# Second layer norm's rows of blocks 1 to 3 on ScalarE, closing of blocks 0 to 2 on ScalarE and GpSimd, new unit order

## What was changed

The normalised rows of blocks 1 to 3 are written by ScalarE as an activation with a scale (the reciprocal deviation) and a bias, for which VectorE computes minus mean times reciprocal deviation. Blocks 0 to 2 are closed by a relu on ScalarE, out of PSUM, and an addition on GpSimd; block 3 is still closed by VectorE in one operation. TensorE waits for the relu's reading of the accumulator (`acc_read`) before it starts the next block in it. The order of units is new on all four engines. SyncE's stores wait for GpSimd's addition, the last one for VectorE.

```diff
--- before.py
+++ after.py
@@ -125,6 +125,7 @@
 QP = 2
 NUNIT = 4
 
+SHIFTED = (1, 2, 3,)
 WHOLE_W2 = [(3, 1)]
 
 
@@ -166,26 +167,25 @@
 
 ORDER = {
     "PE":
-        "warm7 t0 gb wc t1 t2 u0 t3 u1 u2 u3 y0 y1 z0 y3 z1 a0 y2 a1 X00 z2 X10 z3 a2 a3 X20 X30 X40 X41 X50 Et0 H41  "
-        "J41 X51 H51 Ex0 J51 Ew00 El0 Ew01 X60 X61 Eo0 Y61 Et1 H61 J61 X62 Y62 Ew02 Ex1 H62 El1 J62 Eq00 Eq01 Eq02  "
-        "Ew03 Eo1 X63 Ew10 Et2 Y64 X64 H64 J64 Ew11 Ew12 Y65 Ex2 X65 H65 J65 El2 Ew13 X66 Eq03 H66 Y66 J66 Ew20 Ew21  "
-        "Eo2 Et3 Eq10 Eq11 Eq12 Eq13 Ex3 Ew22 Ew23 El3 Eq20 Ew30 Ew31 Eo3 Eq21 Eq22 Eq23 Ew32 Ew33 Eq30 Eq31 Eq32  "
+        "warm7 t0 gb wc t1 t2 u0 u1 u2 y0 y1 t3 z0 y2 z1 a0 u3 a1 X00 y3 z2 X10 z3 a2 a3 X20 X30 X40 X41 X50 Et0 H41  "
+        "J41 X51 H51 Ex0 J51 El0 X60 Ew00 Ew01 Eo0 Y61 Et1 X61 H61 J61 Ew02 X62 Ex1 Y62 H62 El1 J62 Eq00 Eq01 Ew03  "
+        "Ew10 Eo1 X63 Eq02 Et2 Y64 X64 H64 J64 Ew11 Ew12 Y65 X65 H65 J65 Ex2 Ew13 X66 El2 Eq03 H66 Y66 J66 Ew20 Ew21  "
+        "Eo2 Et3 Eq10 Eq11 Eq12 Eq13 Ex3 Ew22 Ew23 El3 Ew30 Eq20 Eq21 Eo3 Ew31 Ew32 Eq22 Eq23 Ew33 Eq30 Eq31 Eq32  "
         "Eq33",
     "ACT":
-        "load table t0 gb wc t1 t2 t3 y0 adj y1 lw0 y3 a0 y2 a1 G00 ew0 G10 a2 T00 lw1 a3 T10 G20 G30 T20 T30 G40 F40  "
-        "T40 hb0 hb1 hb2 G50 F50 G41 T50 F41 eb T41 hb3 G51 F51 T51 ew1 ew2 ew3 G60 F60 T60 Eo0 lw2 Em00 G61 F61 T61  "
-        "Ex1 Em01 Em02 G62 F62 T62 Eo1 G63 F63 T63 Em03 Em10 G64 F64 T64 Ex2 Em11 G65 F65 T65 Em12 Em13 G66 F66 T66  "
-        "Eo2 Em20 Em21 Ex3 Em22 Em23 Eo3 Em30 Em31 Em32 Em33",
+        "load table t0 gb wc t1 t2 adj y0 t3 y1 lw0 a0 a1 y2 G00 y3 T00 ew0 G10 a2 lw1 a3 T10 G20 G30 T20 T30 G40 F40  "
+        "hb0 T40 hb1 hb2 hb3 G50 F50 G41 T50 F41 eb T41 G51 F51 T51 lw2 ew1 G60 F60 Eo0 T60 ew2 Em00 G61 F61 En1 T61  "
+        "ew3 Ex1 Em01 Em02 G62 F62 T62 Eo1 G63 F63 T63 Em03 Em10 G64 F64 T64 Em11 En2 G65 F65 Ex2 Em12 T65 Em13 Ef0  "
+        "G66 F66 T66 Eo2 Em20 Em21 En3 Ex3 Ef1 Em22 Em23 Eo3 Em30 Ef2 Em31 Em32 Em33",
     "DVE":
-        "ls0 ls1 u0 ls3 u1 ls2 u3 z0 u2 z1 a0 a1 eb0 eb1 z2 C00 z3 a2 C10 a3 K10 K00 C20 eb2 C30 K20 K30 C40 eb3 eb4  "
-        "K40 Es0 C50 I41 K50 C41 En0 K41 Ey0 I51 Ex0 C51 L41 K51 L51 Ep0 Eg0 Ec0 Er0 Eh0 C60 K60 Ek00 Ek01 Em00 Es1  "
-        "I61 C61 En1 K61 Ek02 Ex1 Em01 Em02 Ep1 Eg1 I62 Ec1 C62 Er1 Eh1 K62 L62 Ek03 C63 Ek10 K63 Em03 Es2 Em10 I64  "
-        "C64 En2 K64 Ek11 Ek12 Ex2 Em11 I65 C65 Ep2 Eg2 K65 Ec2 Ek13 Ef0 Em12 Em13 Er2 I66 C66 Eh2 K66 L66 Ek20 Es3  "
-        "Ek21 Em20 En3 Em21 Ef1 Ex3 Ek22 Ek23 Ep3 Eg3 Ec3 Er3 Eh3 Em22 Em23 Ek30 Ek31 Em30 Ef2 Ek32 Ek33 Em32 Em33  "
-        "Ef3",
+        "ls0 ls1 ls2 u0 u1 u2 ls3 z0 z1 a0 u3 a1 C00 z2 eb0 K00 z3 C10 a2 a3 K10 eb1 C20 C30 K20 eb2 K30 C40 eb3 K40  "
+        "Es0 C50 eb4 I41 K50 C41 En0 K41 Ey0 I51 Ex0 C51 L41 K51 L51 Ep0 Eg0 Ec0 Er0 Eh0 C60 Ek00 K60 Es1 Em00 Ek01  "
+        "I61 Ev1 C61 Ek02 K61 Ex1 Em01 Em02 Ep1 I62 Eg1 Ec1 C62 Er1 Eh1 K62 L62 Ek03 Ek10 C63 K63 Em03 Em10 Es2 I64  "
+        "C64 Ek11 K64 Ev2 Ek12 Em11 I65 C65 Ex2 Ek13 K65 Ep2 Em12 Eg2 Ec2 Em13 Er2 I66 Eh2 C66 K66 L66 Ek20 Es3 Ek21  "
+        "Ev3 Em20 Em21 Ex3 Ek22 Ek23 Ep3 Eg3 Ec3 Er3 Eh3 Em22 Em23 Ek30 Ek31 Em30 Ek32 Ek33 Em32 Em33 Ef3",
     "Pool":
-        "const0 lp1 lp0 lp3 gbias lp2 lw0a lw0b ew0a ew0b lw1a e10 e11 e12 e13 e20 hb0 e21 hb1 hb2 lw1b p0 e22 e23  "
-        "const1 hb3 e30 e31 lw2a ew1a ew1b p1 lw2b ew2a ew2b ew3a ew3b e4 p2 p3",
+        "const0 lp0 lp1 lp2 gbias lp3 lw0a lw0b ew0a ew0b e10 const1 e20 lw1a e11 e12 e13 hb0 lw1b hb1 hb2 hb3 p0 e21  "
+        "e22 ew1a e23 e30 e31 ew1b ew2a ew2b p1 ew3a lw2a lw2b e4 p2 ew3b f0 p3 f1 f2",
 }
 
 
@@ -267,6 +267,7 @@
         mv2 = sb("mv2", [P, TILES, 2])
         ve2 = sb("ve2", [P, TILES])
         rs2 = sb("rs2", [P, TILES])
+        shift2 = sb("shift2", [P, TILES])
         xn2 = sb("xn2", [P, TILES, P])
         xn2T_hi, xn2T_lo = hi_lo("xn2T", [P, TOK])
         logits, cand = sb("logits", [P, TILES, E]), sb("cand", [P, TILES, E])
@@ -310,10 +311,10 @@
 
         x2T_ready = sems("x2T_ready", NBLOCK)
         x2_ready, ln2_stat, ln2_moments, ln2_var, ln2_rstd = (sem(n) for n in ("x2_ready", "ln2_stat", "ln2_moments", "ln2_var", "ln2_rstd"))
-        xn2_ready, xn2T_ready, xn2T_hi_ready, xn2T_lo_ready = (sem(n) for n in ("xn2_ready", "xn2T_ready", "xn2T_hi_ready", "xn2T_lo_ready"))
+        shift2_ready, xn2_ready, xn2T_ready, xn2T_hi_ready, xn2T_lo_ready = (sem(n) for n in ("shift2_ready", "xn2_ready", "xn2T_ready", "xn2T_hi_ready", "xn2T_lo_ready"))
         logits_ready, pick_step, oh_ready, ohT_ps_ready, ohT_ready = (sem(n) for n in ("logits_ready", "pick_step", "oh_ready", "ohT_ps_ready", "ohT_ready"))
         mid_ready, mid_masked, hm_ready, hm_lo_ready, hm_used = (sem(n) for n in ("mid_ready", "mid_masked", "hm_ready", "hm_lo_ready", "hm_used"))
-        out_ready = sem("out_ready")
+        acc_read, out_ready, last_ready = sem("acc_read"), sem("out_ready"), sem("last_ready")
         stored = sem("stored")
 
         N_CONST = 3
@@ -415,7 +416,7 @@
                     sp.dma_start(ew_raw[r * E + t * P // HE:r * E + (t + 1) * P // HE, W2_AT:W2_AT + E * HE], w2_v[r, t]).then_inc(w2_loaded, 16)
 
             for k in range(NBLOCK):
-                sp.wait_ge(out_ready, k + 1)
+                sp.wait_ge(*((out_ready, k + 1) if k < NBLOCK - 1 else (last_ready, 1)))
                 sp.dma_start(out_d[:, cols(k)], out_sb[:, cols(k)]).then_inc(stored, 16)
             sp.wait_ge(stored, 16 * NBLOCK)
 
@@ -534,6 +535,10 @@
                     x2_final_p2(int(n))
                 elif kind == "e4":
                     x2_final_p3()
+                elif name[0] == "f":
+                    k = int(name[1])
+                    pool.wait_ge(acc_read, k + 1)
+                    nc.gpsimd.tensor_tensor(out_sb[:, cols(k)], out_sb[:, cols(k)], x2T[:, cols(k)], ALU.add).then_inc(out_ready, 1)
                 else:
                     k = int(name[1])
                     power(ve2, ln2_var, rs2, mv2, ln2_moments, k + 1, slice(tiles(k).start, tiles(k).stop), ln2_rstd)
@@ -782,7 +787,7 @@
                     o = acc_ps[:, 0:BLOCK]
                     if j == 0:
                         if k > 0:
-                            pe.wait_ge(out_ready, k)
+                            pe.wait_ge(acc_read, k)
                         pe.wait_ge(eb_cat_made, 3)
                         pe.wait_ge(ohT_ready, k + 1)
                         nc.tensor.matmul(o, eb_cat[:, 0:P], ohT[0:3 * E, cols(k)], start=True, stop=False)
@@ -905,12 +910,22 @@
                 nc.scalar.activation(tc[:, u, 0:N], cell[:, u, 0:N], ACT.Tanh).then_inc(tanh_ready[k], 1)
 
             def expert(kind, k, j=None):
-                if kind == "x":
+                if kind == "n":
+                    act.wait_ge(shift2_ready, SHIFTED.index(k) + 1)
+                    for n, j in enumerate(tiles(k)):
+                        last = nc.scalar.activation(xn2[:, j, :], misc_ps[:, n * P:n * P + P], ACT.Identity,
+                                                    bias=shift2[:, j:j + 1], scale=rs2[:, j:j + 1])
+                    last.then_inc(xn2_ready, 1)
+                elif kind == "x":
                     act.wait_ge(xn2T_ready, k + 1)
                     hi_of(xn2T_hi[:, cols(k)], misc_ps[:, 0:BLOCK]).then_inc(xn2T_hi_ready, 1)
                 elif kind == "o":
                     act.wait_ge(ohT_ps_ready, k + 1)
                     nc.scalar.copy(ohT[:, cols(k)], misc_ps[:, :].bitcast(BF16)[0:4 * E, 0:BLOCK]).then_inc(ohT_ready, 1)
+                elif kind == "f":
+                    act.wait_ge(hm_used, NUNIT * (k + 1))
+                    act.wait_ge(x2T_ready[k], X2T_PIECES[k])
+                    nc.scalar.activation(out_sb[:, cols(k)], acc_ps[:, 0:BLOCK], ACT.Relu).then_inc(acc_read, 1)
                 else:
 
                     i = k * NUNIT + j
@@ -1101,6 +1116,12 @@
                     dve.wait_ge(ln2_rstd, k + 1)
                     dve.wait_ge(ln2_moments, k + 1)
                     normalize(xn2, by_tile, mv2, rs2, rows).then_inc(xn2_ready, 1)
+                elif kind == "v":
+                    ts = slice(tiles(k).start, tiles(k).stop)
+                    dve.wait_ge(ln2_rstd, k + 1)
+                    dve.wait_ge(ln2_moments, k + 1)
+                    nc.vector.scalar_tensor_tensor(out=shift2[:, ts], in0=mv2[:, ts, 0], scalar=-1.0, in1=rs2[:, ts],
+                                                   op0=ALU.mult, op1=ALU.mult).then_inc(shift2_ready, 1)
                 elif kind == "y":
                     dve.wait_ge(xn2T_ready, k + 1)
                     nc.vector.tensor_copy(xn2T_hi[:, cols(k)], misc_ps[:, 0:BLOCK]).then_inc(xn2T_hi_ready, 1)
@@ -1130,7 +1151,7 @@
                     dve.wait_ge(hm_used, NUNIT * (k + 1))
                     dve.wait_ge(x2T_ready[k], X2T_PIECES[k])
```

(2 more changed lines are left out.)

## What the kernel has to compute

```python
def _layernorm(x, axis=-1, eps=1e-05):
    m = jnp.mean(x, axis=axis, keepdims=True)
    v = jnp.var(x, axis=axis, keepdims=True)
    return (x - m) / jnp.sqrt(v + eps)

def gnn(x, adj, Wg0, bg0, Wg1, bg1, Wih, Whh, bih, bhh):      # MAX_SKIP = 4
    h = relu(einsum('ts,bsh->bth', adj, x @ Wg0 + bg0))
    h = relu(einsum('ts,bsh->bth', adj, h @ Wg1 + bg1))
    for p in range(1, MAX_SKIP + 1):
        nw = Tv // p                                          # windows of p tokens
        wins = h[:, :nw * p, :].reshape(Bv * nw, p, Hd)
        last = _lstm_last(Wih[p - 1], Whh[p - 1], bih[p - 1], bhh[p - 1], wins)
        h = h.at[:, arange(nw) * p + (p - 1), :].set(last.reshape(Bv, nw, Hd))
    return h

def ffn(x, router_w, router_b, W1, b1, W2, b2):               # 32 experts, D 128, hidden 32
    logits = xf @ router_w.T + router_b
    idx = argmax(logits, axis=-1)
    h = relu(einsum('nd,ndh->nh', xf, W1[idx]) + b1[idx])
    out = relu(einsum('nh,nhd->nd', h, W2[idx]) + b2[idx])
    return out.reshape(x.shape)

x = x + gnn(_layernorm(x), adj, ...)                          # x: 32 x 256 x 128, f32
x = x + ffn(_layernorm(x), ...)
```

## Where the time went without the edit

| what | before |
|---|---|
| median of 3 runs, us | 88.9 (88.86 to 89.34) |
| profiled execution's own time, us | 89.32 |
| span of its slowest core (3), us | 87.5 (others from 86.0) |
| TensorE matmul busy, us | 80.8 (92%), 519 instructions |
| VectorE busy, us | 66.9 (76%), 193 |
| ScalarE busy, us | 52.7 (60%), 122 |
| GpSimd busy, us | 29.6 (34%), 72 |
| granted TensorE clock, mean | 1.00 |
| share of the chain that ended last | PE 72%, VectorE 8%, ScalarE 6%, DMA 5% |

### One profiled run, no edit

How to read it: one execution, slowest core, us unless ns; L and a number is a source line. 1 busy time by engine, 2 the same in 40 slices (tenths; PEclk the granted TensorE clock), 3 DMA queues, 4 the chain that set the end, 5 groups by cost and what they waited for, 6 DMA issues and landing times.

```text
span 87.5 us, 1703 instructions; the slowest of 8 cores (86.0 to 87.5 us)
## 1 busy us (share of the span) xinstructions
PE 80.8 (92%) x519; PEld 70.2 (80%) x519; DVE 66.9 (76%) x193; ACT 52.7 (60%) x122; POOL 29.6 (34%) x72
## 2 busy tenths in 40 slices
PE   5979899999999999789999999999999699999970
PEld 1549598998988877668796899899999499989960
DVE  1330973455876789978999997999999899999960
ACT  2435263699988995977839538766748343515410
POOL 6007474028357994405899032120000040000000
PEclk9999999999999999999999999999999999999999
DMA  1689998832110000000000000000001000100101
GB/s 37 111 281 220 250 286 258 304 119 72 48 45 7 4 0 0 0 0 0 0 7 0 0 0 0 0 0 0 7 4 60 0 0 7 60 0 0 60 0 60
DMA packets 4574, 5.05 MB, mean 58 GB/s; under 512 B 885, under 2 KB 3286, under 8 KB 4566
## 3 DMA queue, kind: packets, MB, share of 16 engines
q1 hardware_dynamic: 4564, 4.95, 19.7%
q10 hardware_dynamic: 2, 0.00, 0.0%
HBM read 4.42 MB, written 0.52 MB: 57 GB/s over the span
## 4 chain that ended last, share of the span: by engine, by line
PE 72%; DVE 8%; ACT 6%; DMA 5%; issue 2%; POOL 2%; SPq 0%; DVEq 0%; POOLq 0%
PE bank L708 11%; DMA x_nat<-in_x_nat 5%; PE bank L664 5%; PE bank L548 5%; PE bank L591 4%; ACT gact L899 4%; PE bank L798 4%; PE bank L802 4%; PE bank L550 4%; PE bank L549 4%; PE bank L799 4%; PE bank L601 4%; PE bank L774 3%; PE bank L778 3%; PE bank L775 3%
## 5 line engine op out<-in xcount | busy, mean ns | idle before, releaser
L899 ACT ACTIVATE gact<-bank,gbias 128x256 f32<-128x256 f32 (+1 forms) x52 | 22.4, 493 | 3.0 <-PE bank L708 1.1
L1120 DVE SCALAR_TENSOR_TENSOR bank<-bank,b,ohT 128x256 f32<-128x256 f32 x32 | 13.5, 482 | 0.0
L921 ACT ACTIVATE hm_hi<-bank 128x512 fp32r<-128x512 f32 x15 | 8.7, 596 | 7.8 <-DVE bank L1120 6.0
L708 PE MATMUL bank<-hf,lw_whole 128*128 128x256 f32 (+1 forms) x40 | 11.1, 413 | 0.0
L950 DVE SCALAR_TENSOR_TENSOR hm_lo<-bank,hm_hi 128x512 fp32r<-128x512 f32 x15 | 9.9, 679 | 0.1
L454 POOL TENSOR_TENSOR ve<-mv,eps 128x2 f32<-128x2 f32 x8 | 2.0, 250 | 23.4 <-DVE mv L959 23.4
L905 ACT ACTIVATE tc<-cell 128x256 f32<-128x256 f32 (+1 forms) x15 | 6.4, 438 | 4.5 <-DVE cell L1024 4.0
L774 PE MATMUL bank<-xn2T_hi,ew_hi 128*128 128x256 f32 x32 | 8.9, 301 | 0.2 <-issue 0.2
L474 POOL TENSOR_TENSOR x2T<-h_of_p,xT 128x64 f32<-128x64 f32 (+6 forms) x18 | 6.1, 365 | 8.0 <-DVE h_of_p L1050 8.0
L708 PEld LDWEIGHTS bank<-hf,lw_whole 128*128 128x128 f32 x40 | 7.1, 190 | 1.7 <-issue 0.2
L798 PE MATMUL bank<-hm_hi,ew_hi 128*128 128x256 f32 x30 | 8.4, 301 | 0.0
(11 more groups left out here) (129 smaller groups left out, 204.9 us busy)
## 6 DMA issues: line engine op xcount, KB each, us to landing
lw_whole<-in_lstm_w SPq DMA_DIRECT2D x4, 256.0 KB, 7.4
lw_raw<-in_lstm_w SPq DMA_DIRECT2D x3, 256.0 KB, 7.0
ew_raw<-in_expert_w SPq DMA_DIRECT2D x33, 16.0 KB, 9.0
x_nat<-in_x_nat SPq DMA_DIRECT2D x4, 128.0 KB, 4.2
xT<-in_xT SPq DMA_DIRECT2D x1, 512.0 KB, 7.4
ew_raw<-in_expert_w SPq DMA_DIRECT2D x1, 512.0 KB, 7.9
out_x<-x_nat SPq DMA_DIRECT2D x4, 128.0 KB, 1.9
adj<-in_adjT SPq DMA_DIRECT2D x1, 256.0 KB, 4.3
```

The lines of the kernel that those rows point to most:

```text
L708: nc.tensor.matmul(gate_ps(k, i, q), lw_whole[:, w, q * P:q * P + P], hf[:, u // 2, 0:N], start=False, stop=True).then_inc(gate_ready[k], 1)
L899: nc.scalar.activation(gact[:, BUFFER[k], q, 0:N], gate_ps(k, i, q), ACT.Tanh if q == G_ else ACT.Sigmoid, bias=gbias[:, b:b + 1]).then_in ...
L1120: last = nc.vector.scalar_tensor_tensor(out=o, in0=o, scalar=b1[:, at:at + 1], in1=ohT[:, cols(k)], op0=ALU.add, op1=ALU.mult)
```

## On the chip

The kernel now needs 1.6% more time.

The changed kernel takes 90.53 us (median of 4 runs) beside 88.88 us of the kernel before (4 runs): 1.0158 times, interval 1.0112 to 1.0204. It is slower.

A forecast was written before the change was run, and what follows sets the result against it. TensorE was taken to bound the kernel where the change acts. 88.9 us plus 1.0 us for the moved fill, less 0.3 us for an earlier X60 and short waits, gave 89.6 us, range 88.0 to 90.4 us.

The forecast's parts named there:

- 1.42 us of fill turn into idle time ... net +1.0 us: Ahead of X60 TensorE idles 1.42 us more; the moved units cover 0.42 us before X61, net +1.0 us.
- an estimated 0.3 us for a start of X60 that comes earlier: At X60, an earlier start through the reordered first stage, and a few short waits, take off 0.3 us.
- I count nothing: Normalising operations and closings taken off VectorE, 3.3 us in all, count as nothing since TensorE doesn't wait for these units.
- The 0.79 us before block 3's transposes: TensorE's 0.79 us wait there hangs on the serial end of the LSTM, which the change leaves alone.

## Looking back

### Why the prediction came out 0.9 us too low

The prediction was 89.6 us, in a range of 88.0 to 90.4; the changed kernel took 90.53 us in place of 88.88 (1.0158 times, 1.0112 to 1.0204). By the medians this is 0.1 us above the range; 1.0158 times 88.88 us would be 90.3 us, inside it. Slower was right, and so was where. That the time came out so near the range is partly luck: the range held nothing for the larger part of the loss. The main cause is the pair of expert units Ew00 and Ew01, moved on TensorE from ahead of the LSTM step X60 to behind it: TensorE is idle 2.38 us before X60 in place of 0.59 us, and on some cores its granted clock then falls to half for 3.4 us. The kernel before with only these two units moved already took 1.0213 times its time (1.0152 to 1.0273); the changed kernel with its idle time filled by useless matmuls, so that the clock stayed up, took only 1.0042 times (1.0012 to 1.0073). So of the 1.4 us that the ratio makes, about 1.0 us are the clock's and 0.4 us the order's. With the two units and the next input products put back ahead on TensorE, and all else as changed, the clock stayed up too and the kernel took 1.0016 times the time before (0.9979 to 1.0053).

Point by point:

- "1.42 us of fill turn into idle time ... net +1.0 us": the mechanism was right and the size nearly. The idle time grew by 1.8 us (0.59 to 2.38), somewhat more than the 1.42 us. On cores at full clock the stretch from X60 to the first recurrent product of step 61 grew by 5.16 - 4.33 = 0.83 us, and by 5.07 - 4.33 = 0.74 us with the two units alone moved. But the fill is not the only thing that holds that product. With the units alone put back ahead of X60 the stretch still took 4.74 us, as the transpose of the pick (Eo0) waited 0.87 us for VectorE, and with the next input products put back too it took 5.30 us, as VectorE's new list puts a masking that waits for the expert pick ahead of the LSTM state. I had read TensorE's list for stalls and VectorE's only for its load.
- The missing term, and the step that failed: the sum priced the idle time by the work that comes back later, at one clock throughout, and put what it does to the clock at nothing. I read from TensorE's rows that it was full before the change and worked out that it would no longer be so, and did not ask what the idle time does to the clock. In the profiled execution after, five of eight cores show a mean granted clock of 0.981, which is one stretch at 1.2 GHz, and take 6.67 us for the stretch that takes 5.16 us on the three cores at full clock: 1.5 us. An expert matmul took 0.42 us there beside 0.28 us. Since the time is that of the slowest core and each of the three timed runs near 90.5 us had three to five such cores, it was paid in each of them. The Trainium skill, "TensorE: Matmul & The Clock Gate", Part 1 ("The HAM clock gate"), says that the clock has two states, 1.2 and 2.4 GHz, and that the first follows idleness. The trace agrees, but it also shows three cores with the same 2.38 us of idle time that kept the higher clock; what decides between the cores stays open.
- "an estimated 0.3 us for a start of X60 that comes earlier": the mean start went from 35.23 to 34.82 us over the eight cores, 0.4 us, and the latest of the cores from 36.16 to 35.11 us. Single cores scatter by 0.9 to 1.6 us, but the kernels agree: in the five profiled ones with the old first stage the first adjacency product starts at 8.55 to 9.08 us in the mean and X60 26.5 to 26.8 us behind it; in the five with the new one at 7.93 to 8.19 us, and X60 26.9 to 27.0 us behind it. So the first product comes 0.6 us earlier or a little more, the way from there to X60 is about 0.3 us longer, and the estimate is borne out.
- "I count nothing" for the units taken off VectorE: right as a sum in this kernel, wrong as a reason. From the first recurrent product of step 61 to the last matmul both kernels take 44.3 us. But this is two effects that cancel. With the transfers alone, in the old order, that stretch took 45.66 us, 1.35 us more, and the kernel 1.0159 times its time (1.0131 to 1.0187), as the rows of a block go from GpSimd over VectorE and ScalarE and TensorE waits for them. With the new order alone, the work left on VectorE, it took 45.09 us. Only together are they neutral. The wait list of the kernel before, which showed few waits of TensorE for VectorE, does not tell what a longer way through other engines will do.
- The 0.79 us before block 3's transposes, which I took as fixed, became 0.99 us.

What stays open: why the clock fell on some cores and not on others, and whether an order exists with the fill ahead of X60 that is faster than the kernel before. Two kernels that put the old order back up to step 61 under the transfers, the one in part and the other whole, ran into new stalls: they took 1.0256 times the time before, and 91.84 to 94.43 us beside 89.54 us.

### What to carry to other kernels

When a dense engine's filler is moved out of a gap, price the gap twice: the work that comes back later, and what the idle time does to TensorE's clock on the slowest of the cores. In this kernel 1.8 us more idle time cost 0.8 us by order on every core and 1.5 us by clock on those where it fell. Then look at which core ends last: as the starts of the cores had drawn together, the slowest span grew by 1.2 us and not by 2.3. Where a gap can't be filled with useful work, matmuls of zeros in it can keep the clock up; here they took the ratio from 1.016 to 1.004. A unit moved to an idle engine must be priced by its whole way (here power on GpSimd, shift on VectorE, rows on ScalarE, transposes on TensorE) and by what stands behind it in each strict list; a change of order and a transfer can each be a loss and together none, so test them apart before one of them is called free.

### What the runs showed of the hardware

- The granted clock fell in single cores and not by die: the same program with the same 2.4 us of idle time kept full clock on three cores of eight and fell on five. Matmuls of zeros, whose result nobody reads, kept it up (in the profiled execution seven cores at 1.000 and one at 0.996; in ten runs one core of 80 fell to 0.980). In 37 executions of the kernel before, whose trace has waits of 0.54 and 0.42 us there, no core had under 0.99; behind a single wait of 1.9 us (the old order put back in part) it fell on five cores of eight.
- Some VectorE operations were stretched while GpSimd worked on SBUF: two picks of 128x32 took 1.58 us in place of 0.41 us beside GpSimd's splits of 128x256, and the 128x2 shift 0.68 in place of 0.16 us. The Trainium skill, "GPSIMD Engine Reference", section 1 ("Specifications"), says that GpSimd's SBUF interfaces are shared with VectorE, with contention for operations with two SBUF inputs. Both stretched operations have two inputs in SBUF, so the trace agrees.
- A ScalarE activation of 128x128 with scale and bias out of PSUM took 454 ns, VectorE's form of it 344 ns; GpSimd's addition of 128x256 took 736 ns, VectorE's closing, which adds and takes the relu at once, 414 ns.
